# One transfer of score maxima per half batch instead of two per chunk, and a layer normalisation moved from VectorE to GpSimd

## The chip, the cores and the metric

The kernel runs on one core of one Trainium2 chip. The metric is the device time of that core in microseconds (us); lower is better. The engines are named as the profile names them: PE (TensorE matmul) and PEld (its weight load, which overlaps PE), DVE (VectorE), ACT (ScalarE), POOL (GpSimd) and SP (SyncE, which here only issues transfers).

## What is computed

A gated cross-attention layer and a gated mixture-of-experts layer on `x` of 64 batches x 128 tokens x 512, in float32.

```python
def attn(q, k, v):       # q (64,128,512): 32 heads of 16; k, v (64,128,128): 8 heads of 16
    scores = einsum('bkgsd,bktd->bkgst', qh, kh) / 4      # 4 query heads g share one key head k
    weights = softmax(scores, axis=-1)
    return einsum('bkgst,bktd->bkgsd', weights, vh)
x = x + tanh(g_xattn[0]) * attn(layernorm(x), ctx_512, ctx_512)
x = x + tanh(g_ffn[0]) * moe(layernorm(x), ...)   # router, top 4 of 32 experts, capacity 64, shared expert
```

## The kernel before, in words

The program has two stages. The first, up to about 740 us, is the attention with the router's logits, a batch at a time; the second is the expert layer, over token tiles, which the change doesn't touch. Every engine has its own hand-written instruction stream (`@block.tensor`, `.scalar`, `.vector`, `.gpsimd`, `.sync`), and semaphores tie them together. The order on an engine is the order of the code.

In the first stage each engine runs `body(B)` for B from 0 to 67: seven turns written out, then a loop of two batches a turn, then the rest written out. Inside a body four chunks `c = 0..3` follow each other; a chunk is 8 of the 32 query heads. Batches overlap: in `body(B)` PE does the first pass of batch B (`p_max`: all scores of a chunk, L704) and the second pass of batch B-1 (`p_exp`: the scores again, now with the maximum taken off, L663).

The maximum goes a long way. DVE reduces `p_max` over the keys to `negmax` (L562, 8 columns a chunk, negated). PE transposes `negmax` to `p_mt` (L712). ACT copies that to `mt` in SBUF (L464). SP then writes it as one row into partitions 0 and 64 of `qt`, the operand of the second pass (L265, two transfers of 4 rows each), so that the matmul of `p_exp` itself takes the maximum off. `p_exp` waits for the row by the semaphores `mrow_in`. This is done once per chunk: four transposes, four copies and eight transfers a batch. The transposition of chunk c of batch B stands at the end of chunk c+1 of the code, and that of chunk 3 at the end of chunk 0 of `body(B+1)`.

What else PE does in `body(B)`, in order after `p_exp`: chunk 0 `pv` (L639, second half of B-2), `q_cols` (L623, query transposes to `p_tq`), `p_max`; chunk 1 `xn` transposes of B-3 (L673), `o_cols` (L649), `q_cols`, `p_max`; chunk 2 `pv` (first half of B-1), the router's logits of B-4 (L686), `q_cols`, `p_max`; chunk 3 `k_cols` of B+1 (L615), `o_cols`, `q_cols` of B+1, `p_max`. The operands of `q_cols` and `k_cols` come from POOL (`q_stacks`, L360 and L364; `k_stacks`, L341 to L344), which splits values in two parts. POOL also works out the inverse roots of the variances (L329, L333), the routing tables (`take_top`, L371 to L381) and, every second batch (`weights_split`), the low part of a slice of weights (L402) after ACT has made the high part (L467).

The first layer normalisation of batch B+1 (`norm_x`, L509, L506) is done by DVE after the reduction of chunk 0 in `body(B)`; it writes `qraw`, which `q_stacks` of POOL reads. The second one (`xn`, L594, L506) is done by DVE in chunk 3; PE transposes its result in chunk 1 of the next body.

SP is a queue that runs in order: a transfer whose wait isn't met holds back all behind it. Input loads (`load_in`, L247) stand in chunk 1.

## Time and profile before

| | us |
|---|---|
| median of 3 runs | 2338.07 (2335.86 to 2340.33) |
| the profiled execution's own time | 2336.49 |
| its span in the trace | 2334.7 |
| granted TensorE clock, mean | 0.996 |
| busy, share of the span | PE 98%, PEld 76%, DVE 50%, ACT 34%, POOL 26% |

The span is divided in 40 slices on the page, of 58 us each. DVE, ACT and POOL are busy in the first 13, at six to nine tenths, and far less after, so the shares above are averages over two stages that differ. In the first stage a batch goes by about every 11 us. Busy times of PE are modelled: matmuls are pipelined, and a busy PE isn't one at its peak. DMA-issuing instructions aren't counted as busy; the timeline lists them under SPq.

### The profile page before, as it was taken

The page shows a single profiled execution, that of the slowest core. Times are in us where ns is not written, and L with a number is a line of the kernel's source. Part 1 is how long each engine was busy: PE and PEld are TensorE (multiplying, and loading weights), DVE is VectorE, ACT ScalarE, POOL GpSimd, SP SyncE. Part 2 cuts the span into 40 slices and gives each one's busy share as a digit, 9 for nine tenths or more (in the row PEclk, how much of TensorE's full clock was granted, in tenths as well). Part 3 has the DMA queues.
Part 4 walks back from the last instruction along what each step waited for, and adds up shares of the span by engine and source line. Part 5 has one row for each costly group of instructions (what it writes and reads, how often), then busy time and mean ns, then how long its engine had stood idle before and what let it go on. Part 6 is the DMA issues. An engine that isn't in the chain of part 4 may idle for free.

```text
span 2334.7 us, 41674 instructions
## 1 busy us (share of the span) xinstructions
PE 2298.7 (98%) x12545; PEld 1775.1 (76%) x12545; DVE 1159.6 (50%) x2218; ACT 799.2 (34%) x1440; POOL 595.6 (26%) x1395
## 2 busy tenths in 40 slices
PE   7999999999998999999999999999999999999999
PEld 5777777777775877787777877777777777777777
DVE  6999999999996842332222323233222232323232
ACT  6888888888885110110101101011010100101010
POOL 5677677667663100000000000000000000000100
PEclk9999999999998999999999999999999999999999
DMA  3555555545545132232222232212322123222411
GB/s 82 137 146 141 137 143 141 140 135 145 143 130 172 21 105 92 69 112 83 83 79 67 94 101 83 79 63 90 111 83 79 63 79 104 84 82 82 141 66 43
DMA packets 271248, 235.15 MB, mean 101 GB/s; under 512 B 122337, under 2 KB 198113, under 8 KB 271202
## 3 DMA queue, kind: packets, MB, share of 16 engines
q1 hardware_dynamic: 266850, 221.90, 31.6%
q0 software_dynamic: 4352, 12.65, 1.9%
q8 instruction: 27, 0.44, 0.1%
q14 instruction: 19, 0.16, 0.0%
HBM read 161.88 MB, written 71.57 MB: 100 GB/s over the span
## 4 chain that ended last, share of the span: by engine, by line
PE 67%; DVE 1%; DMA 0%; issue 0%; DVEq 0%; POOLq 0%
PE acc L1126 7%; PE p_u L1142 7%; PE p_u L1144 7%; PE p_u L1143 7%; PE acc L1127 7%; PE acc L1128 7%; PE p_g L1142 7%; PE p_g L1144 7%; PE p_g L1143 7%; PE p_x L1174 2%; PE p_y L1161 2%; PE p_x L1161 2%; PE p_x L1152 0%; DMA rows<-out_dram 0%; PE p_y L1167 0%; DVE rows L1106 0%
## 5 line engine op out<-in xcount | busy, mean ns | idle before, releaser
L1060 DVE TENSOR_TENSOR act_f<-p_u,act_f 128x512 f32<-128x512 f32 x176 | 121.7, 692 | 984.7 <-PE p_u L1144 984.6
L965 ACT ACTIVATE act_f<-p_g 128x512 f32<-128x512 f32 x176 | 105.3, 598 | 1215.9 <-PE p_g L1144 1194.8
L562 DVE TENSOR_REDUCE negmax<-p_max 128x8 f32<-128x1024 f32 x256 | 312.5, 1221 | 56.5 <-PE p_max L704 54.1
L1126 PE MATMUL acc<-wd_h,hh 128*128 128x512 f32 x704 | 279.9, 398 | 0.0
L1142 PE MATMUL p_u<-xh,wgu_h 128*128 128x512 f32 x704 | 274.5, 390 | 4.0 <-DVE act_f L1060 4.0
L1142 PE MATMUL p_g<-xh,wgu_h 128*128 128x512 f32 x704 | 276.0, 392 | 0.0
L1127 PE MATMUL acc<-wd_l,hh 128*128 128x512 f32 x704 | 274.7, 390 | 0.0
L1128 PE MATMUL acc<-wd_h,hl 128*128 128x512 f32 x704 | 274.7, 390 | 0.0
L1144 PE MATMUL p_g<-xh,wgu_l 128*128 128x512 f32 x704 | 274.5, 390 | 0.0
L1143 PE MATMUL p_g<-xl,wgu_h 128*128 128x512 f32 x704 | 274.4, 390 | 0.0
L1144 PE MATMUL p_u<-xh,wgu_l 128*128 128x512 f32 x704 | 274.4, 390 | 0.0
L1143 PE MATMUL p_u<-xl,wgu_h 128*128 128x512 f32 x704 | 274.3, 390 | 0.0
L441 ACT ACTIVATE probs<-p_exp 128x1024 f32<-128x1024 f32 x256 | 259.6, 1014 | 26.9 <-PE p_exp L663 17.2
L704 PE MATMUL p_max<-kt,qt 128*128 128x256 f32 x1024 | 185.1, 303 | 1.5 <-DVE negmax L562 1.5
L663 PE MATMUL p_exp<-qt,kt 128*128 128x512 f32 x512 | 182.5, 438 | 2.2 <-DMA qt<-mt 2.1
L425 ACT ACTIVATE qt<-p_tq 128x512 fp32r<-128x512 f32 x256 | 151.4, 591 | 59.5 <-PE p_tq L623 58.0
L1126 PEld LDWEIGHTS acc<-wd_h,hh 128*128 128x128 f32 x704 | 132.3, 188 | 47.5 <-DVE hl L1066 13.0
L623 PEld LDWEIGHTS p_tq<-ident,qs 128*128 128x128 f32 x1024 | 120.4, 147 | 58.8 <-ACT qt L425 45.3
L623 PE MATMUL p_tq<-ident,qs 128*128 128x128 f32 x1024 | 161.8, 281 | 2.8 <-POOL qs L364 1.8
L922 POOL DMA_INDIRECT eo<-out_dram,cur_tok x32 | 31.0, 968 | 504.6 <-DMA out_dram<-rows 408.1
L1142 PEld LDWEIGHTS p_u<-xh,wgu_h 128*128 128x128 f32 x704 | 132.2, 188 | 32.2 <-DVE act_f L1060 4.9
L1128 PEld LDWEIGHTS acc<-wd_h,hl 128*128 128x128 f32 x704 | 132.3, 188 | 27.9
(142 smaller groups left out, 3616.7 us busy)
## 6 DMA issues: line engine op xcount, KB each, us to landing
ew<-in_L_ffn_Wg_dram SPq DMA_DIRECT2D x32, 704.0 KB, 6.1
ew<-in_L_ffn_Wu_dram SPq DMA_DIRECT2D x32, 704.0 KB, 7.7
xs<-in_x_dram SPq DMA_DIRECT2D x64, 256.0 KB, 2.7
xres<-in_x_dram SPq DMA_DIRECT2D x64, 256.0 KB, 2.9
out_dram<-x SPq DMA_DIRECT2D x64, 256.0 KB, 2.0
xn_rows<-xn SPq DMA_DIRECT2D x64, 256.0 KB, 3.0
xn_cols<-xnT SPq DMA_DIRECT2D x64, 256.0 KB, 2.6
rows<-out_dram SPq DMA_DIRECT2D x16, 1024.0 KB, 5.2
```

Source lines behind the costliest of these rows:

```text
L425: nc.scalar.activation(qt[b.par][:, c, :], p_tq[:, :], ACT.Copy).then_inc(tq_done, 1)
L441: nc.scalar.activation(probs[c][:, :], p_exp[:, :, :].rearrange("p a b -> p (a b)"), ACT.Exp, scale=float(D) ** -0.5).then_inc(exp_done, 1)
L562: nc.vector.tensor_reduce(negmax[c % 2][:, :].rearrange("p (g i) -> p i g", i=G), p_max[:, :, :].rearrange("p a (h g t) -> p (a h) g t", g ...
L623: last = tr(p_tq[:, 128 * i:128 * i + 128], qs[b.par][:, c, i, :, :].rearrange("p g r -> p (g r)"), ident[:, :])
L663: last = mm(p_exp[:, g2, :], kt[b.par][:, c, 128 * g2:128 * g2 + 128], qt[b.par][:, c, :], start=True, stop=True)
L704: last = mm(p_max[:, i // 2, 256 * (i % 2):256 * (i % 2) + 256], qt[B.par][:, c, 128 * i:128 * i + 128], kt[B.par][:, c, :], start=True, s ...
L1126: mm(acc[:, j, :], a[:, t], wd_h[:, f, :], start=(f == 0), stop=False)
L1127: mm(acc[:, j, :], a[:, t], wd_l[:, f, :], start=False, stop=False)
L1128: last = mm(acc[:, j, :], b[:, t], wd_h[:, f, :], start=False, stop=(f == FC - 1))
L1142: mm(bank[:, :], wgu_h[:, w, k, cols], xh[:, k, :], start=(k == 0), stop=False)
L1143: mm(bank[:, :], wgu_h[:, w, k, cols], xl[:, k, :], start=False, stop=False)
L1144: last = mm(bank[:, :], wgu_l[:, w, k, cols], xh[:, k, :], start=False, stop=(k == KC - 1))
```

## The change

Maxima: `negmax` and `mt` hold two chunks (16 columns, 16 rows). `mt[h]` belongs to half h of a batch (chunks 2h and 2h+1). PE transposes once per half: half 0 in chunk 2 of `body(B)`, half 1 in chunk 0 of `body(B+1)`, and in both cases ahead of `q_cols` instead of behind `p_max`. ACT copies it directly behind its `Exp` and ahead of the other evacuations. SP issues one transfer of 16 rows to both partitions, in chunks 0 and 2. `p_exp` waits for `mrow_in` in chunks 0 and 2 only.

Normalisation: `norm_x` leaves DVE. POOL does it for batch B+2 behind the two inverse roots in `body(B)`. DVE keeps `stats_x`. SP's `load_in(B+3)` moves from chunk 1 to chunk 2, behind the transfer of maxima.

```diff
-            negmax = [sb(f"negmax{i}", [128, 8]) for i in range(2)]
-            mt = [sb(f"mt{i}", [8, 128], F32R) for i in range(2)]
+            negmax = [sb(f"negmax{i}", [128, 16]) for i in range(2)]
+            mt = [sb(f"mt{i}", [16, 128], F32R) for i in range(2)]
-            p_mt = ps("p_mt", [8, 128])
+            p_mt = ps("p_mt", [16, 128])
...
 SP   for c in range(NC):
-                        m = (B - 1, 3) if c == 0 else (B, c - 1)
-                        if m[0].ok:
-                            b, cc = m
-                            wait(sp, mt_done, 4 * b.n + cc + 1)
-                            for g2 in range(2):
-                                sp.dma_start(qt[b.par][64 * g2:64 * g2 + 1, cc, :].bitcast(F32),
-                                             mt[cc % 2][4 * g2:4 * g2 + 4, :].bitcast(F32)).then_inc(mrow_in[cc % 2], 16)
+                        b, h = (B - 1, 1) if c == 0 else (B, 0)
+                        if c % 2 == 0 and b.ok:
+                            wait(sp, mt_done, 2 * b.n + h + 1)
+                            sp.dma_start(qt[b.par][0:65:64, 2 * h:2 * h + 2, :].bitcast(F32),
+                                         mt[h][:, :].bitcast(F32)).then_inc(mrow_in[h], 16)
...
                         if c == 1:
-                            if (B + 3).ok:
-                                load_in(B + 3)
...
+                        if c == 2 and (B + 3).ok:
+                            load_in(B + 3)
...
 POOL
+                def norm_x(b):
+                    pool.wait_ge(rs1_done, b.n + 1)
+                    wait(pool, qs_done, b.n - 1)
+                    alone(pool, spare_p)
+                    nc.gpsimd.tensor_scalar(qraw[b.par][:, :], xs[b.par][:, :], mv1[b.par][:, 0:1], rs1[:, 0:1],
+                                            ALU.subtract, ALU.mult).then_inc(qraw_done, 1)
...
                     if (B - 2).ok:
                         inverse_root(B - 2, stat2, mv2, ve2, rs2, xn_done, rs2_done)
+                    if (B + 2).ok:
+                        norm_x(B + 2)
                     if weights_split(B):
...
 ACT  (behind Exp of chunk c)
+                        b, h = (B - 1, 1) if c == 0 else (B, 0)
+                        if c % 2 == 0 and b.ok:
+                            act.wait_ge(mt_mm, 2 * b.n + h + 1)
+                            wait(act, mrow_in[h], 16 * b.n)
+                            nc.scalar.activation(mt[h][:, :], p_mt[:, :], ACT.Copy).then_inc(mt_done, 1)
...
      (at the end of the chunk)
-                        b, cc = (B - 1, 3) if c == 0 else (B, c - 1)
-                        if b.ok:
-                            act.wait_ge(mt_mm, 4 * b.n + cc + 1)
-                            wait(act, mrow_in[cc % 2], 32 * (2 * b.n + cc // 2))
-                            nc.scalar.activation(mt[cc % 2][:, :], p_mt[:, :], ACT.Copy).then_inc(mt_done, 1)
...
 DVE
-                        if c == 0:
-                            if (B + 1).ok:
-                                norm_x(B + 1)
-                            if (B + 2).ok:
-                                x_stats = stats_x(B + 2)
+                        if c == 0 and (B + 2).ok:
+                            x_stats = stats_x(B + 2)
...
 PE
-                            pe.wait_ge(mrow_in[c % 2], 32 * (2 * b.n + c // 2 + 1))
+                            if c % 2 == 0:
+                                pe.wait_ge(mrow_in[c // 2], 16 * (b.n + 1))
...
+                        b, h = (B - 1, 1) if c == 0 else (B, 0)
+                        if c % 2 == 0 and b.ok:
+                            pe.wait_ge(max_done, 4 * b.n + 2 * h + 2)
+                            wait(pe, mt_done, 2 * b.n + h)
+                            last = tr(p_mt[:, :], negmax[h][:, :], ident[:, :])
+                            last.then_inc(mt_mm, 1)
                         if c < 3 and B.ok:
                             q_cols(B, c + 1)
...
-                        b, cc = (B - 1, 3) if c == 0 else (B, c - 1)
-                        if b.ok:
-                            pe.wait_ge(max_done, 4 * b.n + cc + 1)
-                            wait(pe, mt_done, 4 * b.n + cc)
-                            last = tr(p_mt[:, :], negmax[cc % 2][:, :], ident[:, :])
-                            last.then_inc(mt_mm, 1)
```

PE before, from the last scores of chunk 3 to those of chunk 0 of the next body (line numbers of before; names in brackets are the semaphores waited for):

```order
L704 MATMUL p_max<-kt0,qt0 128x256 x3
L712 MATMUL p_mt<-ident,negmax0 8x128 [waits mt_done,max_done]
L663 MATMUL p_exp<-qt0,kt0 128x512 [waits exp_done,mrow_in0]
L663 MATMUL p_exp<-qt0,kt0 128x512
L639 MATMUL p_pv<-probs2,vals1 32x512 [waits kt_done,pv_done,exp_done]
L639 MATMUL p_pv<-probs2,vals1 32x512
L639 MATMUL p_pv<-probs3,vals1 32x512 x2
L623 MATMUL p_tq<-ident,qs1 128x128 [waits tq_done,qs_done]
L623 MATMUL p_tq<-ident,qs1 128x128 x3
L704 MATMUL p_max<-kt1,qt1 128x256 [waits max_done,kt_done,tq_done]
L704 MATMUL p_max<-kt1,qt1 128x256 x3
L712 MATMUL p_mt<-ident,negmax1 8x128 [waits mt_done,max_done]
```

PE after, the same place (line numbers of the changed kernel):

```order
L716 MATMUL p_max<-kt0,qt0 128x256 x3
L668 MATMUL p_exp<-qt0,kt0 128x512 [waits exp_done,mrow_in0]
L668 MATMUL p_exp<-qt0,kt0 128x512
L643 MATMUL p_pv<-probs2,vals1 32x512 [waits kt_done,pv_done,exp_done]
L643 MATMUL p_pv<-probs2,vals1 32x512
L643 MATMUL p_pv<-probs3,vals1 32x512 x2
L704 MATMUL p_mt<-ident,negmax1 16x128 [waits mt_done,max_done]
L627 MATMUL p_tq<-ident,qs1 128x128 [waits tq_done,qs_done]
L627 MATMUL p_tq<-ident,qs1 128x128 x3
L716 MATMUL p_max<-kt1,qt1 128x256 [waits max_done,kt_done,tq_done]
L716 MATMUL p_max<-kt1,qt1 128x256 x3
```

The transposition at the end of both chunks is gone; one stands between `pv` and `q_cols`.

POOL before, from the inverse roots of one body to `q_stacks` of the next:

```order
L329 TENSOR_SCALAR ve1<-mv1_1 128x1 [waits stat1]
L67 REGISTER_ALU
L333 TENSOR_TENSOR rs1<-ve1,mhalf 128x1 [waits pool_chain,qraw_done]
L329 TENSOR_SCALAR ve2<-mv2_1 128x1 [waits stat2]
L67 REGISTER_ALU
L45 REGISTER_ALU [waits pool_chain]
L333 TENSOR_TENSOR rs2<-ve2,mhalf 128x1 [waits xn_done]
L341 TENSOR_SCALAR ks<-kv1 128x8x16 [waits kv_in1,k_mm]
L342 TENSOR_SCALAR ks<-kv1 128x8x16
```

POOL after, the same place:

```order
L327 TENSOR_SCALAR ve1<-mv1_1 128x1 [waits stat1]
L67 REGISTER_ALU
L331 TENSOR_TENSOR rs1<-ve1,mhalf 128x1 [waits pool_chain,qraw_done]
L327 TENSOR_SCALAR ve2<-mv2_1 128x1 [waits stat2]
L67 REGISTER_ALU
L45 REGISTER_ALU [waits pool_chain]
L331 TENSOR_TENSOR rs2<-ve2,mhalf 128x1 [waits xn_done]
L338 TENSOR_SCALAR qraw1<-xs1,mv1_1,rs1 128x512 [waits rs1_done,qs_done]
L347 TENSOR_SCALAR ks<-kv1 128x8x16 [waits kv_in1,k_mm]
L348 TENSOR_SCALAR ks<-kv1 128x8x16
```

L338 is new: the normalisation of 128 x 512, between the inverse roots and `k_stacks`.

## Rows read from the trace of the kernel before

**Rows 1.** Windows; columns: stretch, length, busy us of PE, PEld, DVE, ACT, POOL, clock, DMA, GB/s.

```profile
400.00:700.00 300.00, 299.26 (x2286) 220.66 (x2285) 278.28 (x573) 264.10 (x478) 210.00 (x530) 1.00 0.51 138
```

**Rows 2.** Timeline (start us, length us, engine, line, operation), 400 to 428 us: the logits.

```profile
403.97 1.08 PE L686 MATMUL p_ot<-wr,xnT 128*128 128x33 f32 x8
...
414.84 1.08 PE L686 MATMUL p_ot<-wr,xnT 128*128 128x33 f32 x8
...
426.06 1.08 PE L686 MATMUL p_ot<-wr,xnT 128*128 128x33 f32 x8
```

**Rows 3.** Timeline, 405 to 406 us: weight load of a transposition of maxima, and the next.

```profile
405.73 0.08 PEld L712 LDWEIGHTS p_mt<-ident,negmax 128*8 128x8 f32 x1
...
405.83 0.30 PEld L663 LDWEIGHTS p_exp<-qt,kt 128*128 128x128 f32 x2
```

**Rows 4.** Groups by form, 120 to 700 us; columns: count, busy us, mean ns, idle before.

```profile
L360 POOL TENSOR_SCALAR qs<-qraw 128x256 fp32r<-128x256 f32 x209 | 79.0, 405 | 89.0 <-PE p_tq L623 56.4 <-DVE qraw L506 32.6
...
L712 PE MATMUL p_mt<-ident,negmax 128*8 128x128 f32 x210 | 57.1, 272 | 0.0
...
L506 DVE TENSOR_SCALAR qraw<-xs,mv,rs 128x512 f32<-128x512 f32 x53 | 28.2, 532 | 0.0
```

**Rows 5.** The same view, two costlier groups of POOL and DVE.

```profile
L364 POOL TENSOR_TENSOR qs<-qraw,qs 128x256 f32<-128x256 f32 x104 | 97.4, 958 | 4.3
...
L506 DVE TENSOR_SCALAR xn<-x,mv,rs 128x512 f32<-128x512 f32 x53 | 45.7, 862 | 0.0
```

**Rows 6.** Timeline, 404 to 414 us: the way of the maxima in one batch.

```profile
404.88 0.64 PE L623 MATMUL p_tq<-ident,qs 128*128 128x128 f32 x4
...
406.14 0.27 ACT L464 ACTIVATE mt<-p_mt 8x128 fp32r<-8x128 f32 x1
...
408.18 0.30 PEld L663 LDWEIGHTS p_exp<-qt,kt 128*128 128x128 f32 x2
...
408.38 1.23 DVE L562 TENSOR_REDUCE negmax<-p_max 128x8 f32<-128x1024 f32 x1 [0.61 <-PE p_max L704]
...
409.38 1.00 ACT L441 ACTIVATE probs<-p_exp 128x1024 f32<-128x1024 f32 x1
...
409.85 0.66 PE L623 MATMUL p_tq<-ident,qs 128*128 128x128 f32 x4
...
413.18 0.30 PEld L663 LDWEIGHTS p_exp<-qt,kt 128*128 128x128 f32 x2
```

**Rows 7.** Transfers, 120 to 700 us: count, KB each, median us from issue to landing.

```profile
out_dram<-x SPq DMA_DIRECT2D x53, 256.0 KB, 2.0
...
xn_rows<-xn SPq DMA_DIRECT2D x52, 256.0 KB, 3.0
...
kv<-in_ctx_dram SPq DMA_DIRECT2D x51, 64.0 KB, 2.3
```

**Rows 8.** Timeline, 407 to 411 us: a pair of transfers of maxima, and its reader.

```profile
407.40 1.30 SPq L265 DMA_DIRECT2D qt<-mt  x2
...
410.82 0.30 PEld L663 LDWEIGHTS p_exp<-qt,kt 128*128 128x128 f32 x2
```

**Rows 9.** Timeline, 410 to 423 us: the second normalisation in two batches, and its reader.

```profile
410.22 0.54 DVE L506 TENSOR_SCALAR xn<-x,mv,rs 128x512 f32<-128x512 f32 x1
...
411.17 0.59 PEld L673 LDWEIGHTS p_pv<-ident,xn 128*128 128x128 f32 x4
...
420.11 0.25 ACT L464 ACTIVATE mt<-p_mt 8x128 fp32r<-8x128 f32 x1
420.26 0.48 ACT L467 ACTIVATE wgu_h<-wst 128x352 f32 x1
...
421.02 0.95 POOL L402 TENSOR_TENSOR wgu_l<-wst,wgu_h 128x352 f32 x1 [0.81 <-ACT wgu_h L467]
421.10 1.16 DVE L506 TENSOR_SCALAR xn<-x,mv,rs 128x512 f32<-128x512 f32 x1
...
422.49 0.42 PEld L673 LDWEIGHTS p_pv<-ident,xn 128*128 128x128 f32 x4 [0.48 <-ACT ot_sb L430]
```

More of the change, by code:

```diff
@@ L386, in body @@
                         inverse_root(B, stat1, mv1, ve1, rs1, qraw_done, rs1_done)
+                        norm_x(B)
                         k_stacks(B)
@@ L389, in body @@
                         inverse_root(B + 1, stat1, mv1, ve1, rs1, qraw_done, rs1_done)
+                        norm_x(B + 1)
                     if (B + 1).ok:
@@ L500, in stats_x @@
                     dve.wait_ge(x_in[b.par], 16 * (b.half + 1))
+                    wait(dve, stat1, b.n)
                     return stats(xs[b.par][:, :], st1)
@@ L507, in layer_norm @@
                                             ALU.subtract, ALU.mult).then_inc(done, 1)
-                def norm_x(b):
-                    wait(dve, qs_done, b.n - 1)
-                    layer_norm(b, xs, mv1, rs1, rs1_done, qraw, qraw_done)
                 def p_out():
@@ L533, in body @@
                         aggregate(B, st1, stats_x(B), mv1, stat1)
-                        norm_x(B)
                         aggregate(B + 1, st1, stats_x(B + 1), mv1, stat1)
@@ L560, in body @@
                             dve.wait_ge(p1_mm, 4 * B.n + c + 1)
-                            wait(dve, mt_mm, 4 * B.n + c - 1)
-                            nc.vector.tensor_reduce(negmax[c % 2][:, :].rearrange("p (g i) -> p i g", i=G),
+                            if c % 2 == 0:
+                                wait(dve, mt_mm, 2 * (B.n - 1) + c // 2 + 1)
+                            nc.vector.tensor_reduce(negmax[c // 2][:, :].rearrange("p (g c i) -> p c i g", g=2, c=2)[:, c % 2, :, :],
                                                     p_max[:, :, :].rearrange("p a (h g t) -> p (a h) g t", g=2, t=128),
                                                     AX.X, ALU.max, negate=True).then_inc(max_done, 1)
-                        if c == 0:
-                            if (B + 1).ok:
-                                norm_x(B + 1)
-                            if (B + 2).ok:
-                                x_stats = stats_x(B + 2)
+                        if c == 0 and (B + 2).ok:
+                            x_stats = stats_x(B + 2)
                         if c == 2 and (B - 4).ok:
@@ L658, in body @@
                         if b.ok:
-                            pe.wait_ge(mrow_in[c % 2], 32 * (2 * b.n + c // 2 + 1))
+                            if c % 2 == 0:
+                                pe.wait_ge(mrow_in[c // 2], 16 * (b.n + 1))
                             wait(pe, exp_done, 4 * b.n + c)
```

## The prediction

> **What bounds the kernel now.** I read the windows first, then the timeline of PE, then who waits for whom. In the steady part of the attention PE's records fill 299.26 of 300 us at full clock, while DVE fills 278.28, ACT 264.10 and POOL 210.00 [rows 1]. The reader should see two things: PE sets the pace, and DVE and ACT have only 7% and 12% to spare, so a small delay on either reaches PE. The next view is the period. The router's logits, which come once a batch, start at 403.97, 414.84 and 426.06 us: 10.87 us, then 11.22 us [rows 2]. Batches alternate so over the whole stretch; the longer ones are those with a slice of weights to split. In these PE's weight load for the `xn` transposes sits idle for 0.48 us and starts at 422.49 [rows 9]. In the shorter ones it starts straight behind `p_exp`. All I expect of the change is in this first stage; the second stage has the same instructions.
>
> Rows are from an execution of 2336.49 us with a span of 2334.7. I sum against 2336.5 and add 1.6 us at the end to come to the median, 2338.07.
>
> **Two transposes fewer a batch.** A transposition of maxima is recorded with 272 ns [rows 4], but it is pipelined with its neighbours. What it takes of PE's issue is the distance from its weight load at 405.73 to the next at 405.83: 0.10 us [rows 3]. The bounds are 0.08 us (the weight load alone) and 0.27 us (the whole record). I take 0.10, since PE's instructions overlap everywhere in these rows. Four go, two come, with 16 columns instead of 8, which I cost the same: 2 x 0.10 x 64 batches = **-12.8 us** (-10 to -35).
>
> **What goes from ACT, SP and DVE.** Two of four copies go from ACT (0.27 us each [rows 6]), six of eight transfers from SP (some 0.6 us each: 1.30 for a pair [rows 8]), and 0.53 us of normalisation from DVE [rows 4]. None of this is PE's time, so its direct worth is nothing; what hides each is PE's own 10.9 us a batch. There is one indirect gain. In the longer batches ACT makes the high weights behind a copy of maxima (420.11, then 420.26 [rows 9]), and POOL's subtraction L402 waits for them. That copy is gone, so L402 starts 0.15 us sooner, and with it ends the `xn` normalisation that it holds up. PE's stall there ends 0.15 us earlier where I had counted 0.10 for the transposition: 0.05 x 32 = **-1.6 us** (0 to -10, the latter if the 0.31 us of stall goes in all 32).
>
> **The normalisation on POOL.** No row shows this operation on POOL. The nearest is L360, also one tensor in and a scalar operation: 405 ns for 256 elements. L364, with two tensors in, takes 958 ns for 256 [rows 4, 5]. So 512 elements cost between 0.6 us (L360 with only its elements doubled, some of the 405 being fixed) and 1.9 us (twice L364). I take 0.7 us, near L360, as it has one tensor in. POOL has room: it waits 56.4 + 32.6 us ahead of L360 in 53 batches for `qraw` [rows 4], which is 1.7 us a batch. (The release named there is partly PE's `p_tq`, but its transposes had long been done; it is DVE's `qraw` that comes last.) That wait goes, since POOL itself will have written `qraw` in the body before. What comes next late on POOL is the second inverse root, which needs DVE's statistics of chunk 2. It isn't on PE's path. With 0.7 us POOL keeps about 1.0 us of slack. **Steady cost 0**, and it would start to cost from some 1.7 us.
>
> **The new waits of PE.** The transposition now stands ahead of `q_cols`, so if it waits, `q_cols`, `p_max` and all behind wait too. In chunk 0 it needs the reduction of chunk 3, which ends at 408.38 + 1.23 = 409.61, and PE comes to it at 409.85, where `q_cols` starts today [rows 6], or 0.10 sooner. Cover: 0.14 to 0.24 us, less the time of two semaphore waits. On ACT the copy now stands ahead of the evacuation of `pv`, which `xn` transposes (chunk 1) and `k_cols` (chunk 3) wait for. In chunk 0 a copy of chunk 3 that stood ahead is gone, so it comes out even; in chunk 2 the evacuation ends some 1.3 us later and just meets `k_cols`. Each of these covers is 0.1 us or so. I allow 0.05 us a batch: **+3 us** (0 to +10).
>
> **The transfer of maxima.** This is where the change is tight. Today the row is asked for over two chunks after its copy. Now: in half 1 PE transposes at 409.8, the record is 0.27 long, and ACT is free at 409.38 + 1.00, less the copy gone ahead of it; so the copy ends near 410.4. `p_exp` of chunk 2 loads its weights at 413.18, and 0.2 sooner with the transposes gone [rows 6]. That leaves 2.6 us. In half 0 PE transposes at 404.88, the copy ends at about 405.45, and `p_exp` of chunk 0 is due at 408.18, less 0.1: again 2.6 us [rows 6]. SP has been idle for some time in both cases, since most of its work is gone, and no large transfer has been issued right ahead. How long does such a transfer take? It has no landing time in the view, because pairs share a semaphore. From below the nearest is 2.0 us (256 KB to DRAM), from above 3.0 us (`xn`, 256 KB) [rows 7]. One row bounds it as it is now: the second of the pair issued from 407.40 goes out at about 408.1, and its reader starts unhindered at 410.82, so it took no more than 2.7 us, with a large transfer just ahead of it [rows 8]. I take 2.2 us for 8 KB with nothing ahead, and so **no wait, 0 us**. At 3.0 us it would be 0.4 us twice a batch.
>
> The Trainium skill, page "SBUF — State Buffer", section "The DMA setup-cost knee", says that a transfer pays a roughly fixed 2 us whatever its size. By it an 8 KB transfer would land in 2.0 us, a little under what I take, and the sum would be the same.
>
> **Once, at the ends.** At the start, PE's first work waits to 10.95 us for `k_stacks` of POOL. POOL now does the normalisation first: +0.7 us. In batch 0 chunk 2 PE waits for a reduction of 1.23 us ahead of `q_cols` instead of beside it: about +0.7. At the end the last half has no `p_max` to hide its transfer: +0.3. **+1.7 us** (0 to +4).
>
> Sum: -12.8 - 1.6 + 0 + 3 + 0 + 1.7 = -9.7 us. 2336.5 - 9.7 + 1.6 = 2328.4; I say **2328 us**, 0.4% less.
>
> **Rivals.**
>
> *The transfer is late (slower).* Landing takes longer than 2.6 us, and `p_exp` waits twice a batch in 63 batches. Each 0.1 us over it costs 12.6 us, so the gain of 9.7 is gone at 2.7 us. At 2.9 us: 0.3 x 2 x 63 = 38, so 2328 + 38 = 2366 us; at 3.0, 2378. For it: one transfer carries four times the bytes from 16 partitions, and 3.0 is seen for a larger one. Against: 2.7 is an upper limit today, under worse conditions. Chance 0.14.
>
> *POOL's work meets `xn` in every batch (same).* In one batch `xn` takes 0.54 us, in the next 1.16 while L402 runs beside it for 0.95 [rows 9]; the mean is 862 ns against 532 for the same operation on `qraw` [rows 4, 5]. POOL and DVE shut each other out. In the shorter batches `xn` ends at 410.76 and PE wants it at 411.17. With POOL running ahead of DVE's `qraw` no longer, its `k_stacks` and L360 (four in a row) slide to where `xn` stands. If these batches get the stall of the others, 0.35 us x 32 = +11 us: 2339 us. Should `xn` be shut out by several of POOL's operations, it is more, up to 1 us x 32 = 32: 2360. For it: everything of POOL moves. Against: one operation of 0.4 us at most has to be waited for, and there is 0.2 to 0.3 us of cover. Chance 0.19 for about the same time, 0.04 for clearly slower.
>
> The Trainium skill, page "SBUF — State Buffer", section "Who interferes with whom", speaks against the move in just this way: the pair of ports that VectorE and GpSimd share is an exclusive lock, and the one that issues second fully blocks until the other's instruction is over. The 1.16 us beside L402 agree with it. By it the normalisation would also block any DVE operation that wants the pair, for 0.7 us a batch.
>
> *The stall of the longer batches goes (faster).* If L402, now behind the normalisation, lets `xn` go first, 0.35 x 32 = 11 us more are won: 2317 us. Chance 0.12.
>
> *The normalisation is dear on POOL.* From 1.7 us POOL sets the pace; at 1.9 us it adds 0.2 x 64 = 13 us: 2341. Chance 0.03.
>
> **How the numbers follow.** Forecast (2322 to 2334): 0.48; the stall gone: 0.12; `xn` met in every batch: 0.19 same and 0.04 slower; late transfer: 0.14; dear normalisation: 0.03. A measurement of this kernel tells about 0.2%, or 4.7 us, from no change, that is 2333.4 to 2342.7. Faster by more: 0.46 of the forecast's 0.48, and 0.12, and a little of the rivals' lower ends: 0.60. Within: 0.20. Slower: 0.20. The range goes from 2315 (the stall gone, with a little more) to 2352, which takes in a transfer of 2.8 us and half of the worse collision.
>
> **What would show it.** The logits' starts should be 10.67 us apart in the shorter batches and about 11.0 in the longer. `p_exp` should show no idle time released by the transfer of maxima; if it does, in chunks 0 and 2, the first rival is true, and the transfer's landing time will tell by how much. The new line on POOL should be 0.6 to 0.9 us long, and L360 should no longer wait. PE's load for the `xn` transposes should wait in every second batch only. A wait of PE at the new transposition for `negmax`, or of `k_cols` for `ot_sb`, would show that the covers of 0.1 us were too thin. The prediction would be wrong above all if PE's transposes turned out to have been hidden, or if the first stage's period grew.

## The result, and the profile after

| | before | after |
|---|---|---|
| median of 8 runs each, us | 2336.70 (2333.93 to 2340.95) | 2328.62 (2326.40 to 2330.40) |
| ratio after to before | | 0.9963, 95% interval 0.9952 to 0.9974 |
| span of the profiled execution, us | 2334.7 | 2325.5 |
| granted TensorE clock, mean | 0.996 | 0.996 |
| busy, share of the span: PE, DVE, ACT, POOL | 98, 50, 34, 26% | 98, 48, 33, 31% |

The time fell by 8.1 us, 0.35%; the forecast was 2328. The total came out as said, but one term of the sum, the length of the normalisation on POOL, was too small by a factor of three, and it is the one to learn from. (The forecast counted from a median of 2338.07 of 3 runs; against the 2336.70 of 8 runs its fall of 9.7 us is 1.6 too large.)

The windows view of after, for the stretch of [rows 1] (stretch, length, busy us of PE, PEld, DVE, ACT, POOL, clock, DMA, GB/s):

```profile
400.00:700.00 300.00, 297.51 (x2263) 217.47 (x2262) 262.61 (x552) 253.08 (x430) 264.36 (x565) 1.00 0.53 144
```

DVE went from 278.28 to 262.61, as it lost a normalisation a batch, and ACT from 264.10 to 253.08, as it lost two copies. POOL went from 210.00 to 264.36, which is 54 us for some 27 batches: 2 us a batch for one added instruction. PE, which filled 299.26 us, fills 297.51. It has begun to wait.

The logits of after, which answer to [rows 2]:

```profile
409.89 1.08 PE L691 MATMUL p_ot<-wr,xnT 128*128 128x33 f32 x8
...
420.62 1.08 PE L691 MATMUL p_ot<-wr,xnT 128*128 128x33 f32 x8
...
431.62 1.08 PE L691 MATMUL p_ot<-wr,xnT 128*128 128x33 f32 x8
```

The batches take 10.73 and 11.00 us by turns. Over all batches between 120 and 680 us the means are 10.88 and 11.19 before (11.035 together), and 10.73 and 11.01 after (10.868). That is 0.167 us less a batch, 8.4 us over these 50 intervals. The weight loads of the last batch's logits, first before, then after:

```profile
738.08 1.78 PEld L686 LDWEIGHTS p_ot<-wr,xnT 128*128 128x128 f32 x8 [0.48 <-issue]
...
726.68 1.78 PEld L691 LDWEIGHTS p_ot<-wr,xnT 128*128 128x128 f32 x8 [0.48 <-issue]
```

They come 11.4 us sooner, while the span is only 9.2 us shorter. So the first stage won 11.4 us in these two executions, and the second lost 2.2, with the same instructions. Near 2230 us, where PE comes back from a wait of 3.4 us, the granted clock of after falls from 2.4 to 1.2 GHz for 3.4 us; its mean over these 10 us is 0.84 (columns as above):

```profile
2230.00:2240.00 10.00, 10.00 (x40) 8.12 (x41) 2.71 (x5) 1.20 (x2) 0.97 (x1) 0.84 0.33 118
```

In the execution of before PE waits 2.75 us at the same place, and the clock stays at 1.00. The 2.2 us are no part of what the change does in the first stage, and differences of 2 or 3 us between single executions are not explained below.

The groups by form of after, 120 to 700 us (count, busy us, mean ns of one, idle before and its releaser), which answer to [rows 4, 5]:

```profile
L338 POOL TENSOR_SCALAR qraw<-xs,mv,rs 128x512 f32<-128x512 f32 x53 | 110.9, 2093 | 0.0
...
L366 POOL TENSOR_SCALAR qs<-qraw 128x256 fp32r<-128x256 f32 x212 | 92.7, 464 | 0.0
...
L370 POOL TENSOR_TENSOR qs<-qraw,qs 128x256 f32<-128x256 f32 x106 | 88.9, 859 | 4.4
...
L517 DVE TENSOR_SCALAR xn<-x,mv,rs 128x512 f32<-128x512 f32 x54 | 39.7, 735 | 4.7 <-POOL rs L331 4.7
```

The normalisation on POOL takes 2.09 us, where DVE took 0.53. The 89.0 us of idle time ahead of `qs` [rows 4] are gone. What POOL and PE wait for is in the waits view of after, same stretch (waiter, what it waits for: us in total, times, longest):

```profile
POOL rs L331 <- POOL ve L327: 23.7, 107, 0.3
...
PEld p_pv L678 <- issue: 13.9, 27, 0.6
...
DVE xn L517 <- POOL rs L331: 4.7, 25, 0.2
...
POOL wgu_l L412 <- ACT wgu_h L477: 1.1, 1, 1.1
POOL ve L327 <- DVE mv L507: 0.6, 1, 0.6
```

POOL waits for its own results every batch (twice for `rs`, and in the routing tables), and for another engine twice in 53 batches. Its round of two batches runs from the start of L338 at 405.24 to the same at 426.98 us: 21.74 us, which is twice 10.87. That the two are equal proves nothing, since every engine repeats with the period; what counts is that POOL's queue practically never waits for another engine. So POOL may be what sets the pace, and two experiments below try this. How that reaches PE is in the timeline (start, length, engine, line; in brackets the idle time before and its releaser):

```profile
405.24 2.09 POOL L338 TENSOR_SCALAR qraw<-xs,mv,rs 128x512 f32<-128x512 f32 x1
...
405.38 0.90 DVE L517 TENSOR_SCALAR xn<-x,mv,rs 128x512 f32<-128x512 f32 x1 [0.18 <-POOL rs L331]
...
406.49 0.42 PEld L678 LDWEIGHTS p_pv<-ident,xn 128*128 128x128 f32 x4 [0.53 <-issue]
...
416.11 0.56 DVE L517 TENSOR_SCALAR xn<-x,mv,rs 128x512 f32<-128x512 f32 x1
...
417.18 0.46 PEld L678 LDWEIGHTS p_pv<-ident,xn 128*128 128x128 f32 x4 [0.18 <-ACT ot_sb L440]
417.69 0.94 POOL L412 TENSOR_TENSOR wgu_l<-wst,wgu_h 128x352 f32 x1
```

In the batches without a split, DVE waits 0.18 us for the inverse root `rs2`, which stands late in POOL's queue; then `xn` takes 0.90 us, and PE's load for its transposes sits idle for 0.53. In the batches with a split, L412 now starts behind `xn`, which takes 0.56 us. The stall of [rows 9] has changed sides: it left the batches with a split, which were the long ones and now take 10.73 us, and came to those without, which now take 11.00.

### The profile page after: what moved, and what is told of

It reads as the page before. It is cut to its first block, busy times and chain, and to the rows that moved or that the text cites. A ratio compares the mean times of both kernels' runs of the same rounds, so it can differ in the third digit from the quotient of the medians.

```text
span 2325.5 us, 40351 instructions
## 1 busy us (share of the span) xinstructions
PE 2282.7 (98%) x12417; PEld 1759.0 (76%) x12417; DVE 1118.3 (48%) x2154; ACT 763.8 (33%) x1312; POOL 718.6 (31%) x1459
## 4 chain that ended last, share of the span: by engine, by line
PE 67%; DVE 1%; DMA 0%; issue 0%; DVEq 0%; POOLq 0%
PE acc L1131 7%; PE p_u L1147 7%; PE p_u L1148 7%; PE p_u L1149 7%; PE acc L1132 7%; PE acc L1133 7%; PE p_g L1147 7%; PE p_g L1148 7%; PE p_g L1149 7%; PE p_x L1179 2%; PE p_y L1166 2%; PE p_x L1166 2%; PE p_x L1157 0%; PE p_y L1172 0%; DMA out_dram<-eo,cur_tok 0%; DMA rows<-out_dram 0%
## 5 line engine op out<-in xcount | busy, mean ns | idle before, releaser
L668 PE MATMUL p_exp<-qt,kt 128*128 128x512 f32 x512 | 163.6, 401 | 0.2
L627 PE MATMUL p_tq<-ident,qs 128*128 128x128 f32 x1024 | 155.2, 275 | 2.6 <-POOL qs L370 1.8
L1149 PEld LDWEIGHTS p_u<-xh,wgu_l 128*128 128x128 f32 x704 | 132.5, 188 | 27.6
L1149 PEld LDWEIGHTS p_g<-xh,wgu_l 128*128 128x128 f32 x704 | 132.4, 188 | 27.7
```

The source lines that it names most:

```text
L627: last = tr(p_tq[:, 128 * i:128 * i + 128], qs[b.par][:, c, i, :, :].rearrange("p g r -> p (g r)"), ident[:, :])
L668: last = mm(p_exp[:, g2, :], kt[b.par][:, c, 128 * g2:128 * g2 + 128], qt[b.par][:, c, :], start=True, stop=True)
L1149: last = mm(bank[:, :], wgu_l[:, w, k, cols], xh[:, k, :], start=False, stop=(k == KC - 1))
```

## The experiments

Ten kernels ran, one of them twice, beside runs of the kernel before on the same chip (medians 2335.96, 2336.74 and 2334.87 us). Where kernels of different chips are compared, the ratios to before count for more than the medians. "The maxima part" is the new way of the maxima with the normalisation left on DVE; "the normalisation part" is the other half alone. The period is the mean of the logits' distances between 120 and 680 us in the profiled execution, of both kinds of batch.

| kernel | us, median | ratio to before, 95% | period | short, long |
|---|---|---|---|---|
| before | 2336.70 | 1 | 11.035 | 10.88, 11.19 |
| after | 2328.62 | 0.9952 to 0.9974 | 10.868 | 10.73, 11.01 |
| maxima part | 2320.53 | 0.9922 to 0.9948 | 10.786 | 10.67, 10.90 |
| normalisation part | 2346.39 | 1.0016 to 1.0050 | 10.883 | 10.88, 10.89 |
| the same, second time | 2347.64 | 1.0034 to 1.0065 | 11.176 | 10.89, 11.47 |
| after, constants as operands | 2324.01 | 0.9936 to 0.9962 | 10.812 | 10.72, 10.90 |
| after, one operand a constant | 2319.07 (one run) | | 10.700 | 10.67, 10.73 |
| after, 0.30 us more on POOL | 2338.29 | 1.0000 to 1.0018 | 11.052 | 10.73, 11.38 |
| after, inverse roots swapped | 2341.84 | 1.0018 to 1.0041 | 11.108 | 10.73, 11.49 |
| maxima part, transposed late | 2340.47 | 1.0008 to 1.0027 | 11.098 | 10.95, 11.24 |
| before, split part later | 2329.02 | 0.9961 to 0.9983 | 10.883 | 10.88, 10.89 |
| maxima part, split part later | 2323.57 | 0.9927 to 0.9954 | 10.808 | 10.73, 10.89 |
| the same, inverse roots swapped | 2317.44 | 0.9911 to 0.9938 | 10.701 | 10.67, 10.73 |

### Each half alone

The maxima part is after with this taken back:

```diff
 DVE  (behind the reduction of chunk 0)
+                            if (B + 1).ok:
+                                norm_x(B + 1)
...
 POOL
-                    if (B + 2).ok:
-                        norm_x(B + 2)
...
```

> The changed kernel with the normalisation given back to VectorE, so the maxima part alone. Theory 1 (in the changed kernel GpSimd, whose new operation takes 2.1 us, sets the pace at 10.87 us a batch): here GpSimd waits for qraw again for over 1 us a batch, and PE sets the pace: 10.67 us in the shorter batches, 10.98 in the longer with the old stall at the xn transposes, mean 10.83; so 12 to 13 us less than before, about 2324 us, and 3 to 5 us less than the changed kernel. Theory 2 (PE sets the pace in the changed kernel too, and its short covers cost the 0.06 us and 0.28 us): the same stalls as in the changed kernel remain, 10.73 and 11.01, about 2328 us.

It took 2320.53 us (2320.23 to 2323.11): 15.4 us under before, nearly twice the gain of the whole change, and 3.5 us less than theory 1 had. The batches take 10.67 us, as it said, and 10.90 instead of 10.98. Its timeline around the two transfers:

```profile
403.87 0.54 SPq L263 DMA_DIRECT2D qt<-mt  x1
...
406.42 0.31 PEld L663 LDWEIGHTS p_exp<-qt,kt 128*128 128x128 f32 x2
...
409.68 0.56 SPq L263 DMA_DIRECT2D qt<-mt  x1
...
412.32 0.30 PEld L663 LDWEIGHTS p_exp<-qt,kt 128*128 128x128 f32 x2
...
414.07 0.94 POOL L400 TENSOR_TENSOR wgu_l<-wst,wgu_h 128x352 f32 x1 [0.41 <-ACT wgu_h L465]
...
414.30 0.99 DVE L504 TENSOR_SCALAR xn<-x,mv,rs 128x512 f32<-128x512 f32 x1
...
415.52 0.42 PEld L673 LDWEIGHTS p_pv<-ident,xn 128*128 128x128 f32 x4 [0.32 <-ACT ot_sb L428]
```

From the issue of the row to the load of the `p_exp` that reads it there are 2.55 and 2.64 us, and nothing waits. In the long batch L400 still stands beside `xn`, which takes 0.99 us. POOL still waits for DVE's `qraw`:

```profile
POOL qs L358 <- DVE qraw L504: 85.8, 52, 2.0
...
POOL wgu_l L400 <- ACT wgu_h L465: 11.8, 27, 1.2
```

That is 1.65 and 0.23, together 1.88 us a batch of room on POOL, and the normalisation that the change puts there takes 2.09.

The normalisation part alone is before with `norm_x` moved to POOL as in the diff of the change.

> The kernel before with the first normalisation on GpSimd, so the other part alone. Theory 1: GpSimd needs 10.87 us a batch, PE 10.88 with its four transposes; both are nearly full, so a batch takes 10.9 to 11.0 us, mean; 0 to 8 us less than before, with 2 us lost at the start: 2330 to 2338 us. GpSimd no longer waits at q_stacks. Theory 2: VectorE is freed of 0.53 us that was on nobody's path, nothing else changes: 2337 us, with the period 10.88 and 11.19 as before.

Here the times fell in two groups: three runs at 2329.46 to 2330.29 us, the profiled one among them, and nine at 2343.7 to 2349.4. In that profile the batches are all 10.88 or 10.89 us long and PE is full: the normalisation keeps the split part L414 away from `xn`, which takes 538 ns, so the long batches' stall is gone, and 10.88 us is what before takes where nothing stalls. POOL waits for DVE only twice, 1.0 us in all. The slower group lies above both expectations; the same kernel was profiled once more for it.

> The normalisation part alone once more, for its profile. It had two groups of times: three runs at 2329.5 to 2330.3 us (the profiled one among them, both periods 10.88 us, PE full) and nine at 2343.7 to 2349.4. Theory 1 (POOL's collisions with DVE settle in one of two patterns): a profile in the slower group shows two batches in 21.98 to 22.0 us (14 to 17 us over 64 batches) at full clock, with POOL again waiting for nobody, and longer means of POOL's two-operand instructions. Theory 2 (the slower group is a disturbance of the chip, not of this kernel): the profile shows periods of 10.88 us again or a lower clock, and the times fall in one group beside the same runs of the kernel before.

It gave 2347.64 us (2344.35 to 2350.31, 4 runs) and a profile of the slower group, at a granted clock of 0.994 and with periods of 10.89 and 11.47 us. Its groups, 120 to 700 us:

```profile
L340 POOL TENSOR_SCALAR qraw<-xs,mv,rs 128x512 f32<-128x512 f32 x52 | 108.9, 2094 | 0.0
...
L414 POOL TENSOR_TENSOR wgu_l<-wst,wgu_h 128x352 f32 x26 | 28.9, 1111 | 0.0
L379 POOL COPY top<-v 128x4 f32 x52 | 33.8, 650 | 0.0
...
L603 DVE TENSOR_TENSOR is_top<-iota_e,idx_f 128x128 f32<-128x128 f32 x52 | 36.1, 695 | 0.0
L519 DVE TENSOR_SCALAR xn<-x,mv,rs 128x512 f32<-128x512 f32 x52 | 41.1, 790 | 0.0
```

In the faster profile L414 takes 939 ns, the copy of four columns in L379 179 ns, `is_top` 285 and `xn` 538. So the same code settles in one of two patterns of meetings between POOL and DVE, 20 us apart (spans 2328.5 and 2348.5). Theory 1 was right in kind only. Pairs of batches take 22.35 us against 22.0 expected. Of POOL's two-operand instructions L414 is longer, but `qs` L372 is shorter, 735 ns against 929, and so is L340 (2213 ns in the faster profile). And POOL does wait for another engine: 9.6 us in 26 batches for DVE's `mv`. What tips an execution into one pattern or the other wasn't found. The kernel before and the change itself showed no second group.

The halves don't add. The maxima alone give -15.4 us; the normalisation alone gives some -6 us in one pattern and +8 to +15 in the other. On top of the maxima it costs 8.1 us by the medians (2328.62 against 2320.53), 6.5 by the ratios to before (0.9963 against 0.9935), and 5.2 by the periods (10.868 against 10.786, for 64 batches). I take it as 5 to 8 us.

### What in the normalisation costs

Constants in place of the two per-partition operands, so that the instruction stays and the normalisation itself is left out:

```diff
-    nc.gpsimd.tensor_scalar(qraw[b.par][:, :], xs[b.par][:, :], mv1[b.par][:, 0:1], rs1[:, 0:1],
-                            ALU.subtract, ALU.mult).then_inc(qraw_done, 1)
+    nc.gpsimd.tensor_scalar(qraw[b.par][:, :], xs[b.par][:, :], 1.0, 0.0,
+                            ALU.mult, ALU.add).then_inc(qraw_done, 1)
```

> The changed kernel with the normalisation on GpSimd taken with the constants 1 and 0 in place of the mean and the inverse root of each partition: that part of the computation is left out, the same 128 x 512 elements are read and written. It tells what makes the operation 2.1 us long. If it is the operands per partition, it falls to about 0.7 us (L366 takes 0.46 for 256 elements with constants). Theory 1: GpSimd is then freed of 1.4 us a batch, waits again, and the period goes to 10.67 in at least every second batch: 4 to 12 us less than the changed kernel. Theory 2: no change, 10.73 and 11.01.

2324.01 us (2322.44 to 2325.35). The groups and waits:

```profile
L338 POOL TENSOR_SCALAR qraw<-xs 128x512 f32<-128x512 f32 x53 | 32.8, 618 | 4.5
...
POOL ve L327 <- DVE mv L507: 60.9, 53, 3.0
```

The same 128 x 512 values cost 0.62 us with constants and 2.09 us with per-partition operands. At 0.62 us POOL waits 1.15 us a batch for DVE's statistics, as the prediction had described for its 0.7. The period is 10.812, near that of the maxima part, with 10.72 us in the short batches where theory 1 had 10.67; the 3.5 us between their medians are within the intervals of their ratios.

With only the mean left out (a constant 0 in its place, the inverse root kept):

> The changed kernel with the mean left out of the normalisation on GpSimd (the constant 0 is subtracted, the inverse root is still taken per partition). With both per partition the operation took 2.09 us, with two constants 0.62 us. If what costs is one step per element for each operand per partition, it takes about 1.35 us; if one such operand already costs it all, 2.1 us.

```profile
L338 POOL TENSOR_SCALAR qraw<-xs,rs 128x512 f32<-128x512 f32 x53 | 106.9, 2017 | 0.0
```

One per-partition operand already brings nearly the whole price, 2.02 us. But this single run took 2319.07 us, with a period of 10.700: 0.167 less than after for 0.08 us less work, and 5 us less than the kernel with constants, whose instruction is 1.4 us shorter. Half of the 0.167 is `qs`: L366 takes 408 ns (four a batch; 464 in after) and L370 930 (two a batch; 859 in after). POOL's other instructions stretch and shrink, probably with what they meet on DVE, by about as much as is at stake here; a sum of durations foretells its round only to 0.1 or 0.2 us a batch. So the price of the normalisation alone doesn't set the time. It fills POOL's room; how much comes out as a longer batch depends on these meetings, and what decides them wasn't found.

### Is POOL the pace?

The other direction: one constant `tensor_scalar` of 128 x 128 more on POOL behind the normalisation.

```diff
                     if (B + 2).ok:
                         norm_x(B + 2)
+                        alone(pool, spare_p)
+                        chain.inc(nc.gpsimd.tensor_scalar(extra[:, :], ident[:, :], 1.0, 0.0, ALU.mult, ALU.add))
...
```

> The changed kernel with one more operation on GpSimd in every body, a copy of 128 x 128 that nobody reads, behind the normalisation; its like (L347) takes 0.30 us. Theory 1: every batch takes 0.27 to 0.3 us longer, 17 to 19 us in all: 2346 us. Theory 2: GpSimd has 36 us of idle in the 300 us of the steady window by its busy time, so 0.3 us a batch finds room, 0 to 2 us.

2338.29 us (2336.37 to 2339.21), 9.7 us over after, and a period of 11.052, 0.184 more. The groups and waits:

```profile
L371 POOL TENSOR_TENSOR qs<-qraw,qs 128x256 f32<-128x256 f32 x105 | 83.4, 815 | 4.3
...
L411 POOL TENSOR_SCALAR extra<-ident 128x128 f32<-128x128 f32 x52 | 15.5, 298 | 4.1
...
DVE xn L520 <- POOL rs L332: 14.9, 27, 0.6
...
PE p_pv L681 <- DVE xn L520: 13.0, 26, 0.5
```

0.30 us went in and 0.18 came out. Part of the rest was taken up by `qs`, 0.044 us shorter, twice a batch. The size lies between the theories (17 to 19 us, or 0 to 2), nearer to neither, but the way it comes about speaks for the first: the inverse root comes later, `xn` waits for it, PE waits for `xn`.

Last, the same work in another order, so that `rs2` comes sooner:

```diff
-                    if (B + 2).ok:
-                        inverse_root(B + 2, stat1, mv1, ve1, rs1, qraw_done, rs1_done)
                     if (B - 2).ok:
                         inverse_root(B - 2, stat2, mv2, ve2, rs2, xn_done, rs2_done)
+                    if (B + 2).ok:
+                        inverse_root(B + 2, stat1, mv1, ve1, rs1, qraw_done, rs1_done)
                     if (B + 2).ok:
                         norm_x(B + 2)
```

> The changed kernel with the inverse root of B-2 (rs2) ahead of that of B+2 and of the normalisation, so that the wait of xn for rs2 (4.7 us in 25 batches) is gone by order, with POOL's work the same. Theory 1 (GpSimd's work, 21.74 us for two batches without a wait for another engine, sets the pace): the mean period stays at 10.87 us and the time at 2327 to 2331 us; another wait of PE takes the old one's place. Theory 2 (only rs2 came late in POOL's queue, its whole work fits): periods of 10.67 and 10.8 us or less, POOL waits for DVE's statistics, 0.1 us or more a batch less: 2328.6 - 7 = 2320 to 2322 us.

Both expectations missed: 2341.84 us (2341.36 to 2343.28), 13.2 over after. Waits:

```profile
PE p_tq L627 <- POOL qs L370: 17.1, 27, 0.7
...
POOL qraw L338 <- POOL rs L331: 12.6, 52, 0.2
```

The wait of `xn` for `rs2` is gone, and PE waits 17.1 us for `qs` of POOL in its place. I had counted POOL's work as unchanged, and it wasn't. The normalisation now stands straight behind the inverse root that it reads, and waits 0.24 us for it, every time; before the swap the other inverse root lay between. The period grew by 0.240 us (11.108 against 10.868). That the two are equal is partly chance, since `qs` changed as well: its four L366 together take about 0.19 us a batch more, its two L370 0.25 less. But the wait of PE moved to another result of POOL and grew, while POOL still waited for no other engine. This speaks for the pace of the queue as a whole, and against a single late result.

### The transfer of maxima

The maxima part with the transposition and the copy at the ends of chunks 0 and 2, behind `p_max` and the other evacuations, as in the kernel before. PE's part of it (ACT's copy moves in the same way):

```diff
 PE
-                        b, h = (B - 1, 1) if c == 0 else (B, 0)
-                        if c % 2 == 0 and b.ok:
-                            ...
-                            last = tr(p_mt[:, :], negmax[h][:, :], ident[:, :])
                         if c < 3 and B.ok:
                             q_cols(B, c + 1)
...
                             last.then_inc(p1_mm, 1)
+                        b, h = (B - 1, 1) if c == 0 else (B, 0)
+                        if c % 2 == 0 and b.ok:
+                            ...
+                            last = tr(p_mt[:, :], negmax[h][:, :], ident[:, :])
```

> The maxima part alone, but with the transposition back at the end of chunks 0 and 2, behind p_max, and ScalarE's copy at the end of the chunk too; still one transfer per half batch. The row then has about 1.6 to 1.7 us from its issue to p_exp instead of 2.55. In the changed kernel's tail p_exp waited for such a row until 1.76 us after its issue. If that is its usual landing time, p_exp waits 0.05 to 0.2 us twice a batch, and the profile names the transfer as releaser: 6 to 25 us more than the maxima part alone, 2327 to 2345 us. If it lands in 1.6 us or less, nothing waits, and the time stays at 2320 us. If it were 2.2 us, as the prediction took: 0.55 x 2 x 63 = 69 us more.

```profile
409.17 0.57 SPq L263 DMA_DIRECT2D qt<-mt  x1
410.94 0.30 PEld L663 LDWEIGHTS p_exp<-qt,kt 128*128 128x128 f32 x2
...
420.12 0.56 SPq L263 DMA_DIRECT2D qt<-mt  x1
421.95 0.30 PEld L663 LDWEIGHTS p_exp<-qt,kt 128*128 128x128 f32 x2 [0.20 <-issue]
...
425.35 0.54 SPq L263 DMA_DIRECT2D qt<-mt  x1
427.16 0.30 PEld L663 LDWEIGHTS p_exp<-qt,kt 128*128 128x128 f32 x2 [0.27 <-issue]
```

2340.47 us, 20 more than the maxima part, 0.31 us a batch. In the two places with a wait PE got the row at 1.83 and 1.81 us after its issue. Of 103 transfers between 120 and 690 us, 77 have a wait of over 0.1 us, and there the load starts 1.76 to 1.84 us after the issue; in the other 26 it starts at 1.73 to 1.75. The waits that the view lists add up to 12.7 us in 57 places, some 0.24 us a batch; most stand as `issue` and not as the transfer, which the expectation had wrong. The end of after shows the landing too, where nothing hides the last half:

```profile
709.49 0.51 SPq L263 DMA_DIRECT2D qt<-mt  x1
...
711.25 0.30 PEld L668 LDWEIGHTS p_exp<-qt,kt 128*128 128x128 f32 x2 [0.39 <-DMA qt<-mt]
```

That is 1.76 us. Against a cover of 2.55 the transfer has 0.8 us to spare. That the change transposes and copies early is worth 20 us to it.

### What made the long batches long

The slice's subtraction on POOL (L402 of before) is put off into the next body, ahead of `take_top`. In the kernel before:

```diff
-                    if weights_split(B):
-                        pool.wait_ge(whi_done, B.pair + 1)
-                        alone(pool, spare_p)
-                        nc.gpsimd.tensor_tensor(w_cols(wgu_l, B.pair), wst_cols, w_cols(wgu_h, B.pair).bitcast(F32), ALU.subtract).then_inc(wlo_done, 1)
...
+                    if B.off == 1 and (not isinstance(B.pair, int) or 0 <= B.pair - 1 < NB // 2):
+                        pool.wait_ge(whi_done, B.pair)
+                        alone(pool, spare_p)
+                        nc.gpsimd.tensor_tensor(w_cols(wgu_l, B.pair - 1), wst_cols, w_cols(wgu_h, B.pair - 1).bitcast(F32), ALU.subtract).then_inc(wlo_done, 1)
                     if (B - 5).ok:
                         take_top(B - 5)
```

> The kernel before with nothing but that subtraction moved in the same way. Theory A: 10.88 us in every batch instead of 10.88 and 11.19, 0.31 x 31 = 9.6 us less than before, 2326 us. Theory B: 2334 to 2336 us. With the run maxima_lo it also gives the maxima part free of that stall: 2 x 0.10 x 64 = 12.8 us by the prediction's step on PE.

2329.02 us (2327.79 to 2332.73), all batches at 10.88 or 10.89, and `xn` at 544 ns where it was 862 [rows 5]. So the 0.31 us of the long batches was the meeting of L402 with `xn` [rows 9], shown by taking it away; this alone is worth as much as the whole change.

The same in the maxima part:

> The maxima part alone, with GpSimd's subtraction of the weight slice (L402 of before) moved one body on, behind q_stacks, so that it can no longer run while VectorE does xn. Theory A (the longer batches of the maxima part alone, 10.90 against 10.67 us, are long because that subtraction holds up xn by 0.45 us): xn takes 0.54 us in every batch and all batches take 10.67 us: 0.23 x 31 = 7 us less than the maxima part alone, 2313 us, 22 us less than before. Theory B (they are long because ScalarE makes the high weights ahead of the evacuation ot_sb that the transposes wait for as well): the longer batches stay within 0.05 us of 10.90, 2319 to 2321 us.

It missed: 2323.57 us (2321.72 to 2323.67), no better than the maxima part. `xn` is short now (571 ns), but it waits:

```profile
DVE xn L504 <- POOL rs L331: 9.3, 26, 0.4
```

The subtraction moved ahead of `rs2` in POOL's queue and made that late. So the inverse roots were swapped here, as in the experiment on POOL's pace:

> The maxima part alone, the slice's subtraction on POOL one body later ahead of the routing tables, and the inverse root of B-2 (rs2, which xn waits for) ahead of that of B+2. With the subtraction moved alone (maxima_lo, 2323.6 us) xn waited 9.3 us in 26 batches for rs2. Theory 1 (that wait was the whole of the missing gain, PE has nothing else to wait for): all batches at 10.67 us, no wait of xn for rs2, and 0.115 us a batch less than the maxima part alone (mean 10.785): 2320.5 - 7.4 = 2313 us, under both kernels. Theory 2 (xn is held up by any long operation of POOL, whichever is beside it): the longer batches stay at 10.85 to 10.9 us with xn at 0.8 us or more, and the time stays at 2320 to 2324 us.

2317.44 us (2315.79 to 2318.28), ratio 0.9925 (0.9911 to 0.9938): the fastest here. `xn` no longer waits and takes 545 ns, batches take 10.67 and 10.73 us. It is 17 us under the kernel before on the same chip (0.75%) and beats the change, whose interval begins at 0.9952. Against the maxima part the medians differ by 3 us, not the 7 expected, and the intervals overlap; in the profiles the logits of the last batch start 5.1 us sooner (718.09 against 723.21). The 0.06 us over 10.67 that every second batch still has goes with a wait for ACT's evacuation, which the swap doesn't touch:

```profile
PEld p_pv L673 <- ACT ot_sb L428: 4.4, 25, 0.2
```

## Why the prediction was right in its total and wrong in a step

**Two transposes fewer, -12.8 us: right.** In the maxima part the short batches went from 10.88 to 10.67 us, 0.21 against 0.20.

**The stall of the long batches, -1.6: right in kind.** There the long batches went from 11.19 to 10.90, 0.08 us more than the short ones, where I had 0.05; that is -2.6 instead of -1.6. In after this gain went another way, since the stall changed sides.

**The normalisation on POOL, steady cost 0: the step that failed.** I took 0.7 us, between bounds of 0.6 and 1.9. It takes 2.09, outside them. Both bounds came from rows with another kind of operand: L360 has a constant, and no row of POOL had per-partition operands over many columns. The constant form does cost 0.62 us, as L360 doubled had said. That two tensors in had to be dearer than one in with a scalar from each partition was a belief, not a row; the range should have been open above. The account of POOL's room was a little short: 1.7 us a batch, where the maxima part shows 1.65 and 0.23 more ahead of the split part, 1.88 in all. The 2.09 us are above either, so POOL's queue lost its waits and set the pace. The rival "the normalisation is dear", which I gave 3 in 100, is what happened. By its rule 2.09 us should have cost (2.09 - 1.88) x 64 = 13 us; it cost 5 to 8. The rest was taken up by POOL's other instructions, which changed, probably with what they met on DVE: against the maxima part the two `qs` L370 take 859 ns instead of 957 and L350 461 instead of 543, while the four L366 went the other way, 464 instead of 405. All of them together are about 0.14 us a batch shorter. I had no term for that.

**The new waits of PE, +3: not seen.** With short batches at 10.67 in the maxima part, 0.21 us less than before, nothing of it can be there. This allowance hid a part of the error above.

**The transfer of maxima, 0: right, and the landing time too large.** 2.55 us of cover against 2.6 foreseen, 1.8 us of landing against 2.2 taken. The first rival (chance 0.14) was 0.8 us from being true. My reason for the missing landing time, that pairs share a semaphore, doesn't hold: after issues single transfers, and the view has no landing time for them either. The roughly fixed 2 us that I cited from the Trainium skill ("SBUF — State Buffer", "The DMA setup-cost knee") is nearer to this than my own bound from the rows was; the measured 1.76 to 1.83 decide.

**The ends, +1.7: right in size, not in its parts.** PE's first work moved from 10.95 to 13.09 us, the length of one normalisation; the first logits from 61.19 to 62.31. I had 0.7 for the first; it grew with the failed term. But the maxima part alone, whose PE starts at 10.92, has its first logits later still, at 62.95, so the late start isn't what costs there, and what does stays open.

**POOL's work meets `xn`: half right.** It does so in the batches where it had not, at 0.90 us. But I had it for both kinds of batch; in the others `xn` was set free, so the stall moved rather than spread. PE's load for the `xn` transposes waits in both kinds, 0.53 and 0.18 us, where I had every second batch only. My marks for the periods, 10.67 and about 11.0 us, came out at 10.73 and 11.01, for other reasons than those given. I also read the 1.16 us of `xn` beside L402 as agreeing with the rule of the Trainium skill ("SBUF — State Buffer", "Who interferes with whom") that the second engine fully blocks. It doesn't quite: `xn` ends at 422.26, 0.29 us behind L402 [rows 9], and alone it takes 0.54, so about half of it was done beside L402.

So the result came about as -15.4 us for the maxima and some +7 for the normalisation on POOL. I had -10.4 for the first (-12.8, -1.6, +3 and 1.0 of the +1.7) and +0.7 for the second. Two errors of opposite sign, 5.0 and 6.6 us, left 1.6 us, and the fall of the median of before from 2338.07 to 2336.70 brought the time itself to within 0.6. That the total was met is luck.

## What to carry to other kernels

Before an operation moves to GpSimd, look for a row there with the same kind of operands, not only the same shape; if there is none, time that one instruction first, since a factor of three lay between constants and per-partition operands. When a change has two halves, time each alone: here a gain of 15 us and a loss of 5 to 8 looked like a modest success. And an engine whose queue never waits for another can set the pace even at 87 to 89% busy: its waits for its own results count too, as a swap of two small instructions showed with 13 us.

## What the runs showed of the hardware that I had not expected

- On GpSimd a `tensor_scalar` of 128 x 512 in float32 takes 2.09 us with two per-partition operands, 2.02 us with one, and 0.62 us with constants; VectorE takes 0.53 us with two.
- The long GpSimd instruction needn't hold VectorE up. In the faster profile of the normalisation part, `xn` and `is_top` run wholly inside it, at 0.54 and 0.28 us, as fast as anywhere here. In every second batch L340 itself takes 2.32 us there instead of 2.09:

```profile
406.17 2.09 POOL L340 TENSOR_SCALAR qraw<-xs,mv,rs 128x512 f32<-128x512 f32 x1
...
406.90 0.54 DVE L519 TENSOR_SCALAR xn<-x,mv,rs 128x512 f32<-128x512 f32 x1
...
407.35 0.28 DVE L603 TENSOR_TENSOR is_top<-iota_e,idx_f 128x128 f32<-128x128 f32 x1
```

  Beside the subtraction, with two tensors in, DVE is held up. In the slower profile `is_top` takes 1.02 us and ends 0.16 us behind it:

```profile
404.81 1.10 POOL L414 TENSOR_TENSOR wgu_l<-wst,wgu_h 128x352 f32 x1
405.05 1.02 DVE L603 TENSOR_TENSOR is_top<-iota_e,idx_f 128x128 f32<-128x128 f32 x1
```

  The rule that I had cited from the Trainium skill ("SBUF — State Buffer", "Who interferes with whom"), that whichever of the two engines issues second on the shared ports fully blocks, comes near the second pair, though some of `is_top` was done before the subtraction ended, and doesn't fit the first. Why `xn` took 0.90 us when it started 0.14 us after L338 in after stays open.
- A kernel whose GpSimd is full can have two times, as here 2330 and 2347 us, from one execution to the next, with a granted clock of 0.996 in the shorter and 0.994 to 0.997 in the longer. The change itself, with less on ACT, didn't show it in 8 runs.
- 8 KB from 16 partitions to 2 reach their reader 1.76 to 1.84 us after their issue on SP, where an engine waited for them.
